# Issuing gathered rows behind a tile's residual instead of ahead of it, on GpSimd of one Trainium2 core

## The chip, the cores and the metric

The kernel runs on one core of a Trainium2 chip. A core has TensorE (PE in the profile, with PEld for its weight loads), VectorE (DVE), ScalarE (ACT), GpSimd (POOL) and SyncE (SP), each with its own stream of instructions, and 16 DMA engines. The engines meet only at semaphores. The metric is the device time of one execution in microseconds, the median of three runs: 542.43 us for the kernel before (542.24 to 544.14).

## The reference

There are 8 batches of 1024 nodes with 128 features each, and an adjacency matrix per batch. For each node the features of its first 25 neighbours (by index) are reduced by a maximum; a node with at most 25 neighbours takes the larger of that and zero. The node's own features and this aggregate go through one linear layer with a bias and a relu, the node's features are added (the residual), and the row is normalised.

```python
mask = A != 0
scores = jnp.where(mask, -jnp.arange(N), -inf)
vals, idx = jax.lax.top_k(scores, 25)
feats = jnp.where((vals > -inf)[..., None], jax.vmap(lambda x, i: x[i])(X, idx), -inf)
agg = feats.max(axis=2)
agg = jnp.where((mask.sum(-1) <= 25)[..., None], jnp.maximum(agg, 0.0), agg)
h = jnp.concatenate([X, agg], axis=-1)
out = relu(einsum('bnf,fo->bno', h, W) + b)
result = layernorm(x + out)
```

## The kernel before

The nodes of a batch are cut into eight tiles of 128. Tiles 1 to 7 have few neighbours per block of 128 columns, so TensorE does their selection: ScalarE makes a mask of the adjacency tile, a DMA transposes it, TensorE ranks the neighbours, one-hot matrices are built by VectorE (`hot`, L861) and ScalarE, TensorE multiplies them with the features, split into three bf16 parts (`pair`, L1184), VectorE takes the maximum out of PSUM (`part`, L866; `agg_t`, L1016), and TensorE does the linear layer (`misc`, L1230 and L1233). ScalarE then takes the relu (`relu_sb`, L719), GpSimd adds the node's features (`y_sb`, L590, the residual), and ScalarE normalises one batch later.

Tile 0 has nodes with many neighbours and goes another way. VectorE searches the 25 indices a batch ahead, GpSimd finishes them (`g_idx`, L534 to L545) and then issues 25 indirect DMAs, called rows here (`g_feat`, L509): row k brings the k-th neighbour of all 128 nodes from the HBM to SBUF, 64 KB each. VectorE reduces the rows in three phases as they land: rows 0 to 9 at L976 in tile 4, rows 10 to 19 at L978 at the start of tile 5, and rows 20 to 24 at L982 in tile 6, each behind a wait on that phase's DMA semaphore (`s_g0`).

All engines walk through the same loop: 8 batches, and in each the steps s = 1 to 7, one per tile. Each engine's order is the order in which its code is written; there is no scheduler. GpSimd's order in a step is set by `step` at L592: the rows of that step (`gather0`, L523, with the limits in `GATHERS`, L513), the residual of the tile before (`residual`, L586, which waits for the relu), in step 4 also `split_rest` (L495, eight subtractions `x_rest` that ScalarE's `x_part`, L685, waits for) and in step 6 `split_low` (L501), then `redo` (L563), which loads a level from memory, branches and steps some semaphores. In step 1 the residuals of the preceding batch's tiles 0 and 7 stand there. In step 7 `index0` (L530) makes the next batch's indices. `relu_sb` has two buffers, so ScalarE's relu of a tile waits for the residual two tiles earlier (L718).

Of the kernel before, what the change touches and what calls it, by code (L numbers as in the profile page):

```python
# [28 lines left out]
K = 25  # L29
# [71 lines left out]
def build(nc, x, adj, W, b, out):  # L101
# [37 lines left out]
    with ctx:  # L139
# [229 lines left out]
        def following(i, q):  # L369
            return (i, 1) if q == 0 else (i + 1, 0)  # L370

        def preceding(i, q):
            return (i, 0) if q == 1 else (i - 1, 1)

        def is_first(i, q):
            return isinstance(i, int) and i == 0 and q == 0
# [76 lines left out]
        def _(pool):  # L453
# [35 lines left out]
            def wait(semaphore, value):  # L489

                pool.wait_ge(semaphore, value)
                pool.nop(nofuse=True)


            def split_rest(i, q):  # L495
                wait(s_high, 2 * i + q + 1)
                for t in range(NT):
                    pool.tensor_tensor(x_rest[:, t], x_sb[:, q, t], x_part[:, q, 0, t], ALU.subtract).then_inc(s_rest, 1)  # L498

            def split_low(i, q):  # L500
                wait(s_mid, 2 * i + q + 1)  # L501
                for t in range(NT):
                    pool.tensor_tensor(x_part[:, q, 2, t], x_rest[:, t], x_part[:, q, 1, t], ALU.subtract  # L503
                                       ).then_inc(s_split, 1)

            def gather(w, signal_of, ks):
                for k in ks:
                    signal = signal_of(k)
                    pool.indirect_dma_start(  # L509
                        out=g_feat[w][:, k, :], out_offset=None, in_=x_rows,  # L510
                        in_offset=bass.IndirectOffsetOnAxis(ap=g_idx[w][:, k:k + 1], axis=0)).then_inc(signal, 16)

            GATHERS = (0, 6, 12, 18, 21, K)  # L513

            def phase_signal(k):

# [6 lines left out]
            def gather0(i, q, s):  # L523
                if s == 1:
                    wait(s_idx0, 2 * i + q + 1)
                    if not is_first(i, q):
                        wait(s_g0max, 2 * i + q)
                gather(0, phase_signal, range(GATHERS[s - 1], GATHERS[s]))

            def index0(batch, bp):  # L530

                val, pick, step = g_val[0], g_pick[0], 3 * (batch - 1)
                wait(s_ex, SEARCH * (batch + 1))
                pool.tensor_scalar(first0[:, :], val[:, 0:1], 0.0, val[:, 0:1], ALU.is_equal, ALU.add).then_inc(s_index, 1)  # L534
                pool.wait_ge(s_index, step + 1)
                pool.tensor_scalar(pick[:, :], val[:, 0:K], 0.0, first0[:, :], ALU.is_equal, ALU.mult).then_inc(s_index, 1)
                pool.tensor_scalar(g_bound[0][:, bp, 0:1], val[:, K:K + 1], 0.0, -BIG, ALU.is_gt, ALU.mult
                                   ).then_inc(s_bound, 1)
                pool.tensor_scalar(g_bound[0][:, bp, 1:2], val[:, 0:1], 0.0, None, ALU.is_gt).then_inc(s_bound, 1)
                pool.wait_ge(s_vp, batch)  # L540
                pool.tensor_scalar(viol[:, 1, MT - 1, MISSED:], eighth[:, :], val[:, K:K + 1], None, ALU.is_gt).then_inc(s_missed, 1)
                pool.wait_ge(s_index, step + 2)
                pool.tensor_tensor(pick[:, :], pick[:, :], val[:, 0:K], ALU.add).then_inc(s_index, 1)
                pool.wait_ge(s_index, step + 3)
                pool.tensor_scalar(g_idx[0][:, :], pick[:, :], -1.0, row_base[:, batch:batch + 1], ALU.mult, ALU.add  # L545
                                   ).then_inc(s_idx0, 1)
# [16 lines left out]
            def redo(i, q, s):  # L563
                again = 2 if s == MT else 1
                if s == 1:
                    wait(s_level, 2 * i + q + 1)
                lv = pool.value_load(level[0:1, q, s - 1:s], min_val=0, max_val=LEVELS)
                with pool.If(lv > 0):
                    with pool.If(lv == LEVELS):
                        remake(i, q, s, redo_no(i, q, s))  # L570
                        if s == MT:
                            remake(i, q, 0, redo_no(i, q, s) + 1)
                    with pool.Else():
                        pool.sem_inc(s_fadj, again)
                        pool.sem_inc(s_fg, again)
                with pool.Else():
                    pool.sem_inc(s_xpair, EXTRA)
                    pool.sem_inc(s_ft, again)
                    pool.sem_inc(s_hotx, 1)
                    pool.sem_inc(s_xused, EXTRA)  # L580
                    pool.sem_inc(s_fidx, again)
                    pool.sem_inc(s_fagg, again)
                    pool.sem_inc(s_fadj, again)
                    pool.sem_inc(s_fg, again)

            def residual(i, q, t):  # L586

                n = NT * (2 * i + q) + ORDER[t]
                wait(s_relu, n + 1)
                pool.tensor_tensor(y_sb[:, q, t], relu_sb[:, ORDER[t] % 2], x_sb[:, q, t], ALU.add).then_inc(s_y, 1)  # L590

            def step(i, q, last):  # L592
                ni, nq = following(i, q)
                pi, pq = preceding(i, q)
                for s in range(1, NT):
                    if s < len(GATHERS):
                        gather0(i, q, s)
                    if s > 1:
                        if s == 2 and not (isinstance(i, int) and i == 0):
                            wait(s_store[q], 16 * i)  # L600
                        residual(i, q, s - 1)
                    elif not is_first(i, q):
                        residual(pi, pq, 0)
                        residual(pi, pq, MT)
                    if s == 4 and not last:
                        split_rest(ni, nq)
                    if s == 6 and not last:
                        split_low(ni, nq)
                    redo(i, q, s)
                    if s == MT and not last:  # L610
                        index0(2 * i + q + 1, nq)
# [29 lines left out]
            split_low(0, 0)  # L641
            split_bias()
            run(step)
            residual(B // 2 - 1, 1, 0)
            residual(B // 2 - 1, 1, MT)
# [725 lines left out]
```

## Time and profile before

| what | us |
|---|---|
| median of three runs | 542.43 |
| the profiled execution | 546.19 |
| its span, first to last instruction | 544.5 |
| TensorE busy | 492.3 (90%) |
| VectorE busy | 493.2 (91%) |
| ScalarE busy | 398.0 (73%) |
| GpSimd busy | 306.5 (56%) |
| of that, the 200 gathered rows (L509) | 195.3 |
| mean granted TensorE clock | 0.981 |

TensorE and VectorE are both near full, GpSimd is not. A busy time is an average over stages with different limits; which engine's wait ends last in a stretch is read from the waits and the chain. GpSimd's busy time holds the making of a row's DMA, not the movement of its data.

### The profile page before, as it was taken

The page shows a single profiled execution, that of the slowest core. Times are in us where ns is not written, and L with a number is a line of the kernel's source. Part 1 is how long each engine was busy: PE and PEld are TensorE (multiplying, and loading weights), DVE is VectorE, ACT ScalarE, POOL GpSimd, SP SyncE. Part 2 cuts the span into 40 slices and gives each one's busy share as a digit, 9 for nine tenths or more (in the row PEclk, how much of TensorE's full clock was granted, in tenths as well). Part 3 has the DMA queues.
Part 4 walks back from the last instruction along what each step waited for, and adds up shares of the span by engine and source line. Part 5 has one row for each costly group of instructions (what it writes and reads, how often), then busy time and mean ns, then how long its engine had stood idle before and what let it go on. Part 6 is the DMA issues. An engine that isn't in the chain of part 4 may idle for free.

```text
span 544.5 us, 14085 instructions
## 1 busy us (share of the span) xinstructions
PE 492.3 (90%) x4600; PEld 345.4 (63%) x4600; DVE 493.2 (91%) x1100; ACT 398.0 (73%) x762; POOL 306.5 (56%) x512
## 2 busy tenths in 40 slices
PE   3786999899998999999998999989998999989991
PEld 2444677567775677566774577657764777657761
DVE  3786999999999999999997999999998999998994
ACT  5843477649994799858994789957996599745854
POOL 3744465557645775457635584557836476557700
PEclk9998999999999999999998999999998999999997
DMA  7673354466737555675536554676676752111102
GB/s 266 184 195 100 85 138 130 130 167 124 143 101 178 148 148 128 155 176 131 143 100 166 147 142 101 138 191 152 123 112 159 173 118 65 40 34 51 48 2 78
DMA packets 84455, 69.52 MB, mean 128 GB/s; under 512 B 56291, under 2 KB 72934, under 8 KB 84326
## 3 DMA queue, kind: packets, MB, share of 16 engines
q1 hardware_dynamic: 77926, 54.93, 41.9%
q0 software_dynamic: 6400, 13.12, 9.0%
q8 instruction: 50, 0.82, 0.7%
q14 instruction: 79, 0.65, 0.4%
HBM read 50.99 MB, written 4.19 MB: 101 GB/s over the span
## 4 chain that ended last, share of the span: by engine, by line
DVE 40%; PE 34%; issue 12%; DVEq 9%; ACT 3%; DMA 1%; POOL 0%; SPq 0%; ACTq 0%; POOLq 0%
PE pair L1184 28%; DVE part L866 19%; DVE hot L861 6%; DVEq L974 5%; DVE agg_t L1016 3%; DVE hot_high L861 2%; DMA adj_sb<-in_adj 1%; PE p_V L1167 1%; DVEq L1120 1%; DVEq L1055 1%; PE misc L1230 1%; DVE g_feat L982 1%; PE p_V L1224 1%; PE misc L1233 1%; DVEq L1032 1%
## 5 line engine op out<-in xcount | busy, mean ns | idle before, releaser
L1184 PE MATMUL pair<-hot,x_part 128*128 128x128 bf16 (+3 forms) x3120 | 401.5, 278 | 14.0 <-DVE part L866 8.0
L1184 PEld LDWEIGHTS pair<-hot,x_part 128*128 128x128 bf16 x3120 | 242.8, 98 | 127.4 <-issue 25.0
L866 DVE TENSOR_REDUCE part<-pair 128x128 f32<-128x1024 f32 (+1 forms) x256 | 279.0, 1099 | 21.8 <-PE pair L1184 19.0
L509 POOL DMA_INDIRECT g_feat<-in_x,g_idx x200 | 195.3, 977 | 84.3 <-issue 70.8
L590 POOL TENSOR_TENSOR y_sb<-relu_sb,x_sb 128x128 f32<-128x128 f32 x64 | 32.0, 500 | 119.4 <-ACT relu_sb L719 118.9
L665 ACT ACTIVATE V<-p_V 128x512 bf16<-128x512 f32 x98 | 57.6, 588 | 39.1 <-PE p_V L1167 39.1
L861 DVE TENSOR_SCALAR hot<-V 128x1024 bf16<-128x1024 bf16 x224 | 78.3, 371 | 0.0
L693 ACT ACTIVATE hot<-V,first_bias 128x1024 bf16<-128x1024 bf16 x56 | 64.0, 1143 | 17.7 <-PE pair L1184 17.7
L708 ACT ACTIVATE hot<-distance,one 128x1024 bf16<-128x1024 bf16 x56 | 64.0, 1143 | 0.2
L701 ACT ACTIVATE distance<-V,second_bias 128x1024 bf16<-128x1024 bf16 x56 | 63.7, 1137 | 0.0
L658 ACT ACTIVATE mask<-adj_sb 128x1024 bf16<-128x1024 uint32 x56 | 58.8, 1051 | 6.2 <-DMA adj_sb<-in_adj 6.2
L719 ACT ACTIVATE relu_sb<-misc 128x128 f32<-128x128 f32 x64 | 17.4, 272 | 50.0 <-PE misc L1233 50.0
L1016 DVE TENSOR_REDUCE agg_t<-part 128x128 f32<-128x512 f32 (+2 forms) x56 | 42.0, 750 | 0.0
L1167 PE MATMUL p_V<-maskT,rank_bf 128*128 128x512 bf16 x98 | 37.4, 381 | 3.2 <-ACT V L665 3.1
L1184 PE MATMUL pair<-hot_high,x_part 128*128 128x128 bf16 (+1 forms) x312 | 36.9, 235 | 0.0
L498 POOL TENSOR_TENSOR x_rest<-x_sb,x_part 128x128 f32<-128x128 f32 x64 | 30.0, 502 | 8.7 <-ACT x_part L681 8.7
L1184 PEld LDWEIGHTS pair<-hot_high,x_part 128*128 128x128 bf16 x312 | 26.5, 98 | 7.5
L503 POOL TENSOR_TENSOR x_part<-x_rest,x_part 128x128 bf16<-128x128 f32 x64 | 27.2, 459 | 2.3 <-ACT x_part L685 2.3
L1230 PE MATMUL misc<-w_sb,xt_sb 128*128 128x128 f32 x128 | 28.1, 301 | 0.0
L1233 PE MATMUL misc<-w_sb,agg_t 128*128 128x128 f32 x128 | 25.6, 281 | 2.3 <-DVE agg_t L1016 2.1
L674 ACT ACTIVATE xt_sb<-p_V 128x512 f32<-128x512 f32 x16 | 9.6, 598 | 24.5 <-PE p_V L1224 24.5
L1178 PEld LDWEIGHTS misc<-ones_bf,maskT 128*128 128x128 bf16 x448 | 19.7, 98 | 11.4 <-issue 3.9
(108 smaller groups left out, 444.7 us busy)
## 6 DMA issues: line engine op xcount, KB each, us to landing
adj_sb<-in_adj SPq DMA_DIRECT2D x56, 512.0 KB
g_adj<-in_adj SPq DMA_DIRECT2D x8, 512.0 KB
x_sb<-in_x SPq DMA_DIRECT2D x8, 512.0 KB, 4.7
out<-y_sb SPq DMA_DIRECT2D x7, 512.0 KB, 5.4
g_feat<-in_x,g_idx POOLq DMA_INDIRECT x200
maskT<-mask SPq DMA_TRANSPOSE x49
out<-y_sb SPq DMA_DIRECT2D x1, 256.0 KB, 2.3
w_sb<-in_W SPq DMA_DIRECT2D x1, 128.0 KB, 6.2
```

Of the source, the lines that this page charges most:

```text
L509: pool.indirect_dma_start(out=g_feat[w][:, k, :], out_offset=None, in_=x_rows, in_offset=bass.IndirectOffsetOnAxis(ap=g_idx[w][:, k:k + 1] ...
L658: nc.scalar.activation(mask[:, par(q, s)], adj_sb[:, par(q, s)].bitcast(U32), ACT.Sign).then_inc(s_mask, 1)
L665: nc.scalar.activation(V[:, q, s - 1, 4 * h:4 * h + 4], p_V[:, :].rearrange("p (b i) -> p b i", i=P), ACT.Copy).then_inc(s_V, 1)
L693: nc.scalar.activation(hot[:, par(q, s), 0], V[:, q, s - 1], ACT.Relu, bias=first_bias[:, 0:1], scale=-1.0).then_inc(s_hot1, 1)
L701: nc.scalar.activation(distance[:, :, :], V[:, q, s - 1], ACT.Square, bias=second_bias[:, 0:1]).then_inc(s_distance, 1)
L708: nc.scalar.activation(hot[:, par(q, s), 1], distance[:, :, :], ACT.Relu, bias=one[:, 0:1], scale=-1.0).then_inc(s_hot2, 1)
L861: dve.tensor_scalar(dst, V[:, q, s - 1, 0:blocks], float(r + 1 - MARK), None, ALU.is_equal).then_inc(s_hot, 1)
L866: dve.tensor_reduce(part[:, par(q, s), :, p], slots_of(q, s, p).rearrange("f k i -> f i k"), AX.X, ALU.max).then_inc(s_used, 1)
L1016: dve.tensor_reduce(agg_t[:, par(q, s)], part[:, par(q, s), :, 0:COUNT[s]], AX.X, ALU.max).then_inc(s_agg, 1)
L1167: pe.matmul(p_V[:, :], rank_bf[:, :], maskT[:, par(q, s), h * N // 2:(h + 1) * N // 2], start=True, stop=True).then_inc(s_Vp, 1)
L1184: last = pe.matmul(dst, x_part[:, q, part_no, kb], one_hot, start=(first and part_no == 0), stop=(final and part_no == PARTS - 1))
L1230: pe.matmul(p_out, xt, w_sb[:, 0], start=False, stop=False)
```

## The change

Two things change, both on GpSimd alone. The 25 rows of a batch are cut 7, 7, 6, 3 and 2 over steps 1 to 5, where they were cut 6, 6, 6, 3 and 4. And in steps 2 to 5 a step's rows stand behind the residual of that step, where they stood ahead of it; in step 1 they still stand ahead of the two residuals of the preceding batch. The waits in `gather0` and `residual`, the number of instructions and their sizes are the same.

```diff
-            GATHERS = (0, 6, 12, 18, 21, K)
+            GATHERS = (0, 7, 14, 20, 23, K)
...
                 for s in range(1, NT):
-                    if s < len(GATHERS):
-                        gather0(i, q, s)
                     if s > 1:
                         if s == 2 and not (isinstance(i, int) and i == 0):
                             wait(s_store[q], 16 * i)
                         residual(i, q, s - 1)
-                    elif not is_first(i, q):
+                    if s < len(GATHERS):
+                        gather0(i, q, s)
+                    if s == 1 and not is_first(i, q):
                         residual(pi, pq, 0)
                         residual(pi, pq, MT)
```

The first place is GpSimd in steps 1 and 2 of the second batch. `g_feat` is a row's gather, `y_sb` a residual, and the load of `level` is the beginning of `redo`. Before:

```order
L545 TENSOR_SCALAR g_idx<-g_pick,row_base 128x25
L509 DMA g_feat<-in_x,g_idx 128x128 x6
L590 TENSOR_TENSOR y_sb<-relu_sb,x_sb 128x128 x2
L567 TENSOR_LOAD level
...
L509 DMA g_feat<-in_x,g_idx 128x128 x6
L590 TENSOR_TENSOR y_sb<-relu_sb,x_sb 128x128
L567 TENSOR_LOAD level
```

The same place with the change:

```order
L545 TENSOR_SCALAR g_idx<-g_pick,row_base 128x25
L509 DMA g_feat<-in_x,g_idx 128x128 x7
L590 TENSOR_TENSOR y_sb<-relu_sb,x_sb 128x128 x2
L567 TENSOR_LOAD level
...
L590 TENSOR_TENSOR y_sb<-relu_sb,x_sb 128x128
L509 DMA g_feat<-in_x,g_idx 128x128 x7
L567 TENSOR_LOAD level
```

One row moved ahead of the two old residuals, and the seven rows of step 2 now follow the residual of tile 1.

The second place is GpSimd in steps 4 and 5 of the same batch, where `x_rest` is `split_rest`. Before:

```order
L509 DMA g_feat<-in_x,g_idx 128x128 x3
L590 TENSOR_TENSOR y_sb<-relu_sb,x_sb 128x128
L498 TENSOR_TENSOR x_rest<-x_sb,x_part 128x128 x8
L567 TENSOR_LOAD level
...
L509 DMA g_feat<-in_x,g_idx 128x128 x4
L590 TENSOR_TENSOR y_sb<-relu_sb,x_sb 128x128
```

With the change:

```order
L590 TENSOR_TENSOR y_sb<-relu_sb,x_sb 128x128
L509 DMA g_feat<-in_x,g_idx 128x128 x3
L498 TENSOR_TENSOR x_rest<-x_sb,x_part 128x128 x8
L567 TENSOR_LOAD level
...
L590 TENSOR_TENSOR y_sb<-relu_sb,x_sb 128x128
L509 DMA g_feat<-in_x,g_idx 128x128 x2
```

`split_rest` stands right behind three rows now, and the last two rows stand behind the residual of tile 4. On the other four engines the order is the same, row for row.

## Rows read from the trace of the kernel before

**Rows 1.** Page: the gathers' DMA queue (packets, MB, share); the chain's share by engine.
```profile
q0 software_dynamic: 6400, 13.12, 9.0%
...
DVE 40%; PE 34%; issue 12%; DVEq 9%; ACT 3%; DMA 1%; POOL 0%; SPq 0%; ACTq 0%; POOLq 0%
```
**Rows 2.** Waits, whole span: who waited for whom, total us, times, longest.
```profile
POOL y_sb L590 <- ACT relu_sb L719: 118.9, 34, 7.9
...
ACT row_work L780 <- POOL y_sb L590: 0.6, 1, 0.6
```
**Rows 3.** Timeline of GpSimd, fourth batch: start us, us, what, [idle before].
```profile
239.35 0.95 POOL L509 DMA_INDIRECT g_feat<-in_x,g_idx  x1 [1.71 <-issue]
...
245.60 0.95 POOL L509 DMA_INDIRECT g_feat<-in_x,g_idx  x1 [0.30 <-issue]
...
260.19 3.86 POOL L498 TENSOR_TENSOR x_rest<-x_sb,x_part 128x128 f32<-128x128 f32 x8
...
268.00 0.94 POOL L509 DMA_INDIRECT g_feat<-in_x,g_idx  x1 [0.30 <-issue]
268.95 0.47 POOL L590 TENSOR_TENSOR y_sb<-relu_sb,x_sb 128x128 f32<-128x128 f32 x1
```
**Rows 4.** Timeline of ScalarE, fourth batch: the relus of tiles 1 to 4, then x_part.
```profile
241.50 0.28 ACT L719 ACTIVATE relu_sb<-misc 128x128 f32<-128x128 f32 x1
...
252.02 0.27 ACT L719 ACTIVATE relu_sb<-misc 128x128 f32<-128x128 f32 x1
...
259.37 0.26 ACT L719 ACTIVATE relu_sb<-misc 128x128 f32<-128x128 f32 x1
...
266.91 0.27 ACT L719 ACTIVATE relu_sb<-misc 128x128 f32<-128x128 f32 x1
...
269.55 1.05 ACT L685 ACTIVATE x_part<-x_rest 128x1024 bf16<-128x1024 f32 x1
```
**Rows 5.** Timeline of VectorE, fourth batch, steps 5 and 6.
```profile
264.27 0.81 DVE L978 TENSOR_TENSOR g_feat<-g_feat 128x640 f32<-128x640 f32 x1
...
266.47 0.55 DVE L861 TENSOR_SCALAR hot<-V 128x1024 bf16<-128x1024 bf16 x2
...
268.33 0.18 DVE L861 TENSOR_SCALAR hot<-V 128x128 bf16<-128x128 bf16 x1
268.43 0.53 DVE L861 TENSOR_SCALAR hot_high<-V 128x128 bf16<-128x128 bf16 x1
...
274.49 0.82 DVE L982 TENSOR_TENSOR g_feat<-g_feat 128x640 f32<-128x640 f32 x1
275.23 0.81 DVE L861 TENSOR_SCALAR hot<-V 128x1024 bf16<-128x1024 bf16 x2
```
**Rows 6.** DMA queues, 268.94 to 274.40 us: packets, MB, share of 16 engines.
```profile
q0 software_dynamic: 64, 0.13, 7.6%
```
**Rows 7.** DMA queues, 270.90 to 274.40 us: q1 first, q0 has no row.
```profile
q1 hardware_dynamic: 679, 0.17, 22.7%
...
```
**Rows 8.** Timeline of GpSimd, sixth batch: the last row ahead of 380.20 us.
```profile
379.15 0.95 POOL L509 DMA_INDIRECT g_feat<-in_x,g_idx  x1 [0.30 <-issue]
```
**Rows 9.** DMA queues, 380.20 to 382.50 us, sixth batch.
```profile
q0 software_dynamic: 32, 0.07, 11.3%
```
**Rows 10.** All 200 rows of line 509: duration ns min/median/max, first and last start.
```profile
L509 POOL DMA_INDIRECT g_feat<-in_x,g_idx x200: 940/947/1513, 31.9 to 514.6; - x100
```
**Rows 11.** Timeline of TensorE, step 1 of two batches: start us, us, [idle before].
```profile
164.26 0.81 PE L1184 MATMUL pair<-hot,x_part 128*128 128x512 bf16 x3 [1.80 <-DVE part L866]
...
165.12 2.75 PE L1184 MATMUL pair<-hot,x_part 128*128 128x512 bf16 x12
...
287.84 1.03 PE L1184 MATMUL pair<-hot,x_part 128*128 128x512 bf16 x3 [2.12 <-DVE part L866]
...
289.10 4.05 PE L1184 MATMUL pair<-hot,x_part 128*128 128x512 bf16 x12
```
**Rows 12.** Windows: busy us (PE, PEld, DVE, ACT, POOL), granted clock, DMA share, GB/s.
```profile
288.00:291.40 3.40, 3.40 (x10) 1.24 (x9) 1.62 (x3) 1.74 (x3) 2.54 (x3) 0.54 0.81 238
```

## The prediction

> **What bounds the kernel now.** I read the chain that ended last first, then the list of waits, then one batch in order of time, the fourth (227 to 288 us), on GpSimd, ScalarE and VectorE. The chain is VectorE and TensorE in turn, 40% and 34%, and GpSimd has no share of it [rows 1]. The waits say the same from the other side: GpSimd waits 118.9 us for relus, and the only wait of another engine for a residual is 0.6 us, once, near the end [rows 2]. The reader should also see what is absent: in the whole list VectorE never waits for GpSimd or for a gathered row. So neither thing that the change moves, residual or row, sets an end today. What can change the time is what the new order makes late, or what it makes collide.
>
> **The change part by part.**
>
> Count: 200 rows and 64 residuals before and after, nothing added. So GpSimd's busy time stays, and the sum is made of waits and collisions only.
>
> The residuals of tiles 1 to 4 come earlier, by up to a step's rows. Nobody waits for them [rows 2], so this is worth 0. In step 1 a seventh row, 1.25 us, stands ahead of the preceding batch's tile-0 residual. The step length of a row comes from five steps between 239.35 and 245.60 us [rows 3], 1.25 us each, of which 0.95 is the row and 0.30 the pause. That residual's reader is the relu of tile 1, which comes at 241.50 us [rows 4], far behind step 1's rows: 0.
>
> The rows of steps 2 to 5 come later, because the residual now waits for its relu in front of them. I walk through the fourth batch.
> - Step 2: the relu of tile 1 ends at 241.78 [rows 4], the residual takes 0.47 [rows 3] and, with some 0.15 to 0.3 for starting, the seven rows run from 242.7 to 251.2 (six steps of 1.25 and 0.95). Before, this step's rows began at 239.35.
> - Step 3: the relu of tile 2 ends at 252.29, its residual at 252.9, six rows run from 253.2 to 260.4.
> - Step 4: the relu of tile 3 ended at 259.63, so the residual goes at 260.4, without a wait, and three rows run from 261.05 to 264.5. Then `split_rest`, 3.86 us [rows 3], to 268.4.
> - Step 5: the relu of tile 4 is long done (267.18), the residual ends at 268.9, and two rows run from 269.05 to 271.25. Before, the last row's issue ended at 268.94, so it is 2.3 us later.
> `redo` needs GpSimd's sequencer alone. Its whole cost showed where it followed a residual that had been waited for (1.71 us ahead of 239.35 [rows 3]); it now stands behind queued rows, which cover it. That gives GpSimd idle time back that nobody waits for: 0.
>
> Three readers could be late. VectorE's second phase at 264.27 [rows 5] needs row 19, whose issue ends at 260.4: 3.9 us for landing. ScalarE's `x_part` at 269.55 [rows 4] needs `split_rest`, done at 268.4 instead of 264.05 [rows 3]: 1.1 us of cover left. VectorE's third phase at 274.49 [rows 5] needs the last row, whose issue ends at 271.25: 3.2 us left. All of it hangs on the distance from the relu of tile 2 to the third phase, 22.5 us here.
>
> What does landing take? A row is 32 packets (6400 for the 200 [rows 1]). The last row's issue ends at 268.94 [rows 3], 64 packets, two rows' worth, move behind it, and from 270.90 on that queue moves none [rows 6, 7], so the last row landed within 1.9 us. A slow case: a row's issue ends at 380.10 in the sixth batch, and in the 2.3 us from 380.20 its queue moves 32 packets, one row's worth [rows 8, 9], where 64 moved in under 2 us above; a row can then be 2.4 us or more on its way. So landing takes from under 1.9 to over 2.4 us, against a cover of 3.2 and 3.9. I take no stall: 0, with 1 us in each of 8 batches as the other end, 8 us.
>
> Collisions on VectorE's side: where GpSimd is at work, a one-hot instruction of VectorE is sometimes longer. In step 5 the gathers went beside a pair at 0.55 us and a small one at 0.53, where its like took 0.18 just before; a pair at 275.23, beside a residual and the subtractions of `split_low`, took 0.81 [rows 5]. With the change, `split_rest` (seven times) takes the place of gathers in step 5. If every pair goes from 0.55 to 0.81, that is 7 x 0.26 = +1.8 us; if each small one goes from 0.53 back to 0.18, it is 7 x 0.35 = -2.5 us. Since GpSimd still works through most of the step, I take a little on the side of the subtractions, +0.1 us a batch, +0.7 us.
>
> Here the Trainium skill has a rule that speaks against the change. The trace first: 200 rows took 0.94 to 1.51 us each, with a median of 0.95 [rows 10], under whatever VectorE was doing. The page "SBUF — State Buffer", section "SBUF: two separate sides", says that GpSimd cannot write the descriptors of a DMA while VectorE holds the port that they share, and gives about 620 ns alone against about 3100 ns overlapped. By that price the two last rows would each be some 2.5 us late, and VectorE would stall; by the trace's longest row they are 0.57 us late each. The trace decides here for the mild case, and the stall stays as a rival below.
>
> The sum: 546.19 (the profiled execution, 1.7 us of it around its span) + 0 + 0 + 0.7 = 546.9 us. The profiled execution stands 3.76 us above the median of the runs, so for the median I add the same 0.7: 543.1 us.
>
> **The rivals.**
>
> The last rows land late, slower. VectorE stands in order at L982, and everything behind it, the reductions that free TensorE's buffers included, waits with it. It decides once the last row lands more than 3.2 us behind the end of its issue, or GpSimd is that much later than I worked out. For it: two of the longest rows, 2 x 0.57 us [rows 10], leave 2.1 us, less than the slow landing. Against it: the typical row is 0.95, and the measured landing in this very place is under 1.9. Its price is 0.8 to 1 us in each of 8 batches, 543.1 + 6.4 = 549.5 us.
>
> `split_rest` ends behind 269.55, and ScalarE stands at `x_part` with the next tile's one-hots behind it. For it: only 1.1 us of cover. Against it: lateness of ScalarE reaches VectorE only through TensorE, which is ahead of VectorE in these steps (it waits 1.8 to 2.1 us for VectorE at the seam [rows 11]). Price 0.5 us in 7 batches, 546.6 us.
>
> The clock, faster. At the seam from step 7 to step 1 TensorE waits for VectorE. After a wait of 1.80 us the next twelve matmuls took 2.75 us; after 2.12 us they took 4.05 [rows 11], with a granted clock of 0.54 [rows 12], nearly the lower of the two levels (1.2 of 2.4 GHz). Such a fall costs 4.05 - 2.75 = 1.3 us. If VectorE's collisions shrink by the full 2.5 us and such a fall goes, the time is 542.43 - 2.5 - 1.3 = 538.6 us. For it: the same seam ran at either level in this one execution, so small shifts could decide it. Against it: the change does nothing in step 7, where this wait is made. One fall more is +1.3 us, inside the likeliest case.
>
> **How the numbers follow.** No stall: 0.75, with a range of its own from 539.9 (-2.5) to 544.9 (+0.7, a further +0.5 and one fall more). Late rows 0.10, late `x_part` 0.05, clock and collisions 0.10. A difference under 0.5%, 2.7 us, cannot be told from no change here, so the borders are 539.7 and 545.1. Faster is the last rival, 0.10. Slower is the late rows, 0.10, and most of the late `x_part`, 0.03. The rest, 0.77, is no change. The range from 540.0 to 546.3 leaves out the late rows and the clock rival, together about 0.2.
>
> **What would show it right or wrong.** Right: VectorE still has no wait for a row or GpSimd; L982 starts at the same distance from the relu of tile 2 (22.5 us); the last two rows start behind `split_rest`, about 17 us behind that relu; `x_part` follows its predecessor on ScalarE without idle time. Wrong: idle time of VectorE ahead of L978 or L982; ScalarE idle ahead of L685; the one-hots of step 5 at another mean by more than 0.2 us; another number of stretches at the lower clock. The forecast as a whole falls if the median leaves 539.7 to 545.1.

## The result, and the profile after

The changed kernel takes 554.44 us in the median (551.32 to 555.54, 8 runs) against 542.83 (541.49 to 544.31, 8 runs) of the kernel before on the same chip: a ratio of 1.0207 with a 95% interval from 1.0183 to 1.0230. It is slower by 11.6 us. The forecast was 543.1 us, its range ended at 546.3, and neither of the two slower rivals was the cause. The two profiled executions have spans of 553.4 and 544.5 us, 8.9 us apart, at nearly the same mean granted clock (0.976 and 0.981); the profiled execution of the kernel before took 546.19 us, 3.4 above its median, so the two profiles show 8.9 of the 11.6 us.

First the page of the kernel after: the chain's shares by engine, then three groups (busy us, mean ns of one | idle time ahead).

```profile
DVE 38%; PE 37%; issue 11%; DVEq 8%; ACT 3%; DMA 1%; POOL 0%; SPq 0%; ACTq 0%; POOLq 0%
...
L866 DVE TENSOR_REDUCE part<-pair 128x128 f32<-128x1024 f32 (+1 forms) x256 | 278.8, 1099 | 20.0 <-PE pair L1184 17.3
...
L861 DVE TENSOR_SCALAR hot<-V 128x1024 bf16<-128x1024 bf16 x224 | 87.1, 409 | 0.0
...
L498 POOL TENSOR_TENSOR x_rest<-x_sb,x_part 128x128 f32<-128x128 f32 x64 | 27.6, 464 | 9.1 <-ACT x_part L681 9.0
```

The same groups of VectorE and of GpSimd's subtractions in the kernel before:

```profile
L861 DVE TENSOR_SCALAR hot<-V 128x1024 bf16<-128x1024 bf16 x224 | 78.3, 371 | 0.0
...
L498 POOL TENSOR_TENSOR x_rest<-x_sb,x_part 128x128 f32<-128x128 f32 x64 | 30.0, 502 | 8.7 <-ACT x_part L681 8.7
```

Three things are to be seen. GpSimd still has no share of the chain, as in [rows 1]. The one-hots of line 861 are 8.8 us longer in sum, with the same count and shapes. And GpSimd's subtractions became 2.4 us shorter: part of the time went from one engine to the other, and VectorE lost more than GpSimd got back. The reductions of line 866 did not move (279.0 us before, from the same list).

The waits of the kernel after (total us, times, longest):

```profile
POOL y_sb L590 <- ACT relu_sb L719: 144.3, 41, 16.9
...
PE pair L1184 <- DVE part L866: 14.4, 15, 2.1
...
ACT row_work L780 <- POOL y_sb L590: 0.6, 1, 0.6
```

The last line is the same as in [rows 2]: nobody else waits for a residual. VectorE's list again has no wait for a gathered row. What grew most besides GpSimd's own waiting is TensorE's wait for VectorE, from 8.0 to 14.4 us, and ScalarE's wait for TensorE ahead of the relu, from 50.0 to 58.2.

Where the time went is seen in the lengths of the steps, taken from the start of one L1016 of VectorE (it closes a tile) to the next. Step 5 runs from a batch's fourth L1016 to its fifth; there are seven such steps with a `split_rest` in them.

| step 5, us | batches 1 to 7 |
|---|---|
| before | 7.31, 7.25, 7.05, 7.31, 7.31, 7.31, 7.25 |
| after | 8.05, 7.82, 9.76, 7.82, 8.07, 9.89, 7.82 |

The sum of the differences is 8.4 us of the span's 8.9. The other steps nearly cancel. Step 6 is 1.5 us longer in sum: the residual and `split_low` begin earlier and lie beside other one-hots (0.68 us instead of 0.42 in the first batch). Step 4 is 0.5 us shorter, and step 1 is 1.4 us longer over four batches and 1.4 us shorter in one; it comes up again below. In step 5 of the third batch the difference is 2.7 us at once. VectorE there, in the kernel after (start us, us, what):

```profile
205.45 0.81 DVE L978 TENSOR_TENSOR g_feat<-g_feat 128x640 f32<-128x640 f32 x1
206.19 0.41 DVE L861 TENSOR_SCALAR hot<-V 128x1024 bf16<-128x1024 bf16 x1
206.52 1.21 DVE L866 TENSOR_REDUCE part<-pair 128x128 f32<-128x1024 f32 x1
207.66 3.26 DVE L861 TENSOR_SCALAR hot<-V 128x1024 bf16<-128x1024 bf16 x2
```

and GpSimd in the same stretch:

```profile
205.55 1.54 POOL L509 DMA_INDIRECT g_feat<-in_x,g_idx  x1 [0.30 <-issue]
207.11 3.12 POOL L498 TENSOR_TENSOR x_rest<-x_sb,x_part 128x128 f32<-128x128 f32 x8
210.20 0.63 POOL L590 TENSOR_TENSOR y_sb<-relu_sb,x_sb 128x128 f32<-128x128 f32 x1
```

The two one-hots at 207.66, a large and a small one, take 3.26 us where such a pair took 0.55 [rows 5]. Its first one was 2.86 us long (0.41 at 206.19) and ended just behind GpSimd's eight subtractions, which began 0.55 us ahead of it and ran through without a break, 3.12 us. VectorE has no idle time there: its instruction had begun, and took seven times as long as its like.

### The profile page after: what moved, and what is told of

Read it like the earlier page. It is cut to its first block, busy times and chain, and to the rows that moved or that the text cites. A ratio compares the mean times of both kernels' runs of the same rounds, so it can differ in the third digit from the quotient of the medians.

```text
span 553.4 us, 14085 instructions
## 1 busy us (share of the span) xinstructions
PE 490.9 (89%) x4600; PEld 344.2 (62%) x4600; DVE 503.8 (91%) x1100; ACT 398.4 (72%) x762; POOL 308.5 (56%) x512
## 4 chain that ended last, share of the span: by engine, by line
DVE 38%; PE 37%; issue 11%; DVEq 8%; ACT 3%; DMA 1%; POOL 0%; SPq 0%; ACTq 0%; POOLq 0%
PE pair L1184 30%; DVE part L866 17%; DVE hot L861 7%; DVEq L974 5%; DVE agg_t L1016 2%; DVE hot_high L861 2%; DMA adj_sb<-in_adj 1%; PE p_V L1167 1%; DVEq L1055 1%; PE misc L1230 1%; DVE g_feat L982 1%; PE p_V L1224 1%; DVEq L1120 1%; PE misc L1233 1%; DVE found L928 1%
## 5 line engine op out<-in xcount | busy, mean ns | idle before, releaser
L1184 PE MATMUL pair<-hot,x_part 128*128 128x128 bf16 (+3 forms) x3120 | 399.8, 278 | 23.2 <-DVE part L866 14.4
L866 DVE TENSOR_REDUCE part<-pair 128x128 f32<-128x1024 f32 (+1 forms) x256 | 278.8, 1099 | 20.0 <-PE pair L1184 17.3
L590 POOL TENSOR_TENSOR y_sb<-relu_sb,x_sb 128x128 f32<-128x128 f32 x64 | 33.7, 526 | 144.6 <-ACT relu_sb L719 144.3
L861 DVE TENSOR_SCALAR hot<-V 128x1024 bf16<-128x1024 bf16 x224 | 87.1, 409 | 0.0
L719 ACT ACTIVATE relu_sb<-misc 128x128 f32<-128x128 f32 x64 | 17.4, 272 | 58.2 <-PE misc L1233 58.2
L1016 DVE TENSOR_REDUCE agg_t<-part 128x128 f32<-128x512 f32 (+2 forms) x56 | 42.0, 750 | 0.0
L498 POOL TENSOR_TENSOR x_rest<-x_sb,x_part 128x128 f32<-128x128 f32 x64 | 27.6, 464 | 9.1 <-ACT x_part L681 9.0
L503 POOL TENSOR_TENSOR x_part<-x_rest,x_part 128x128 bf16<-128x128 f32 x64 | 29.0, 487 | 2.3 <-ACT x_part L685 2.3
L674 ACT ACTIVATE xt_sb<-p_V 128x512 f32<-128x512 f32 x16 | 9.6, 597 | 22.5 <-PE p_V L1224 20.9
```

The costliest lines, as they stand in the source:

```text
L861: dve.tensor_scalar(dst, V[:, q, s - 1, 0:blocks], float(r + 1 - MARK), None, ALU.is_equal).then_inc(s_hot, 1)
L866: dve.tensor_reduce(part[:, par(q, s), :, p], slots_of(q, s, p).rearrange("f k i -> f i k"), AX.X, ALU.max).then_inc(s_used, 1)
L1016: dve.tensor_reduce(agg_t[:, par(q, s)], part[:, par(q, s), :, 0:COUNT[s]], AX.X, ALU.max).then_inc(s_agg, 1)
L1184: last = pe.matmul(dst, x_part[:, q, part_no, kb], one_hot, start=(first and part_no == 0), stop=(final and part_no == PARTS - 1))
```

## The experiments

Theory A was formed from this comparison: the loss is VectorE held up by the eight subtractions of `split_rest`, which the change moved from the end of step 4 to beside the one-hots of step 5. Its rivals: the new counts of rows, the residuals' new place, or the rows being late. The expectations of the first group use letters for these, and A is this theory. Kernels from e4 on can have other line numbers by a few (a one-hot of L861 is L862, L864, L865, L867 or L871 there, and L976 and L978 shift alike).

### First group: which part of the change

**e1_order.** The changed order with the old counts.

```diff
-            GATHERS = (0, 7, 14, 20, 23, K)
+            GATHERS = (0, 6, 12, 18, 21, K)
```

> The order alone: rows behind the residual in steps 2 to 5, with the old counts 6, 6, 6, 3 and 4. Theory A (the eight subtractions of split_rest now run beside the large one-hots of step 5 on VectorE, and the two lock each other out): split_rest stands as late as in the changed kernel, so the one-hots lose as much as there (about 8 us over seven batches), and on top rows 19 and 24 are issued later than there, so VectorE may wait for them up to 1 us a batch: 554 to 562 us. Theory B (the loss comes from the new counts, 7 rows in steps 1 and 2): 542 to 545 us.

Measured: 574.92 us, ratio 1.0602 [1.0578, 1.0626]. All theories missed. With the old counts row 19, which L978 needs, is issued in step 4, behind that step's residual, and not in step 3 as in the changed kernel, and the trace has the wait that the prediction feared (VectorE's waits, then one L978):

```profile
DVE g_feat L978 <- DMA g_feat<-in_x,g_idx: 15.2, 8, 2.7
```
```profile
276.14 2.77 DVE L978 TENSOR_TENSOR g_feat<-g_feat 128x640 f32<-128x640 f32 x1 [1.65 <-DMA g_feat<-in_x,g_idx]
```

So the rows can be late, here 15.2 us in eight waits, and the counts of the change prevent just that. But L978 also takes 2.77 us instead of 0.81: in all seven batches it met the subtractions and did not end before they had.

**e2_counts.** The old order with the new counts.

```diff
-            GATHERS = (0, 6, 12, 18, 21, K)
+            GATHERS = (0, 7, 14, 20, 23, K)
```

> The counts alone: 7, 7, 6, 3 and 2 rows, ahead of the residual as before. Theory A: split_rest begins within 1 us of where it began before, so nothing is lost: 541 to 546 us. Theory B (the counts): 552 to 556 us, near the changed kernel's 554.4.

Measured: 557.57 us, ratio 1.0284 [1.0243, 1.0325]. A's number missed too, though `split_rest` still stands at the end of step 4. VectorE and GpSimd in the fourth batch:

```profile
266.29 3.60 DVE L976 TENSOR_TENSOR g_feat<-g_feat 128x640 f32<-128x640 f32 x1
```
```profile
264.70 0.96 POOL L509 DMA_INDIRECT g_feat<-in_x,g_idx  x1 [0.30 <-issue]
265.68 0.46 POOL L590 TENSOR_TENSOR y_sb<-relu_sb,x_sb 128x128 f32<-128x128 f32 x1
266.09 3.11 POOL L498 TENSOR_TENSOR x_rest<-x_sb,x_part 128x128 f32<-128x128 f32 x8
```

It is the same loss at another instruction: L976, 0.81 us alone, took 3.42 to 3.80 us in four batches. So it isn't the one-hots of step 5 as such. In the kernel before, L976 meets the subtractions too, in all seven batches, and there GpSimd gave way: the eight took 3.86 us [rows 3], not 3.1, and L976 at most 1.05.

**e3_rest_first.** The changed kernel with `split_rest` ahead of step 4's three rows, so off step 5.

```diff
+                    if s == 4 and not last:
+                        split_rest(ni, nq)
                     if s < len(GATHERS):
                         gather0(i, q, s)
...
-                    if s == 4 and not last:
-                        split_rest(ni, nq)
```

> The changed kernel with one thing undone: in step 4 split_rest stands ahead of the three rows, behind the residual. The rows stay as late as in the changed kernel, or later. Theory A: split_rest is back beside the end of step 4, the one-hots of step 5 get their time back, 542 to 547 us. Theory C (the lateness of the rows themselves, by their DMA traffic or by VectorE waiting for them): no gain, 553 to 557 us.

Measured: 560.33 us, ratio 1.0336 [1.0306, 1.0366]; missed. Step 5 did get its time back (7.04 us in all seven batches), and step 4 lost more: L976 was 3.39 to 3.83 us long in five of seven batches.

**e4_rest_late.** The kernel before, with `split_rest` behind the first three rows of step 5.

```diff
-                    if s < len(GATHERS):
+                    if s == 5:
+                        gather(0, phase_signal, range(GATHERS[4], GATHERS[4] + 3))
+                        if not last:
+                            split_rest(ni, nq)
+                        gather(0, phase_signal, range(GATHERS[4] + 3, K))
+                    elif s < len(GATHERS):
                         gather0(i, q, s)
...
-                    if s == 4 and not last:
-                        split_rest(ni, nq)
```

> The kernel before with one thing done: split_rest stands behind the first three rows of step 5, so that it begins about where it does in the changed kernel, while residuals stand behind the rows as before and rows 0 to 23 are not later. Theory A: the one-hots of step 5 are long again, 550 to 556 us. Theory C: 542 to 545 us.

Measured: 560.19 us, ratio 1.0332 [1.0302, 1.0363]. The direction is A's, the size above it: a one-hot of 2.47 to 2.49 us in all seven batches. So moving this one chain makes the kernel before slower than the whole change does, without a residual or a count being touched. (The last row stands behind the chain there; VectorE has no wait for a row in its trace.)

### Second group: the chain's length and its work

**e9_after_thin.** The changed kernel with the subtractions cut to 8 of 128 columns; `x_rest` is set to zero once at the start, so the rest of the low parts of x is left out.

```diff
-                    pool.tensor_tensor(x_rest[:, t], x_sb[:, q, t], x_part[:, q, 0, t], ALU.subtract).then_inc(s_rest, 1)
+                    pool.tensor_tensor(x_rest[:, t, :8], x_sb[:, q, t, :8], x_part[:, q, 0, t, :8], ALU.subtract).then_inc(s_rest, 1)
```

> The changed kernel, with each x_rest subtraction cut from 128 columns to 8 (the other columns of x_rest stay 0, so the low parts of x are left out), with its place, its count and its signals kept. Theories chain and work: VectorE's one-hots of step 5 keep 0.42 us, the step falls to about 7.1 us, and the time is 541 to 546 us. Theory rows: the step stays at 7.8 to 9.9 us and the time at 552 to 556 us.

Measured: 545.45 us, ratio 1.0032 [0.9998, 1.0067]. Step 5 is 7.14 to 7.25 us and the longest one-hot 686 ns (the row gives ns min/median/max):

```profile
L862 DVE TENSOR_SCALAR hot<-V x224: 178/414/686, 26.9 to 522.6; 128x1024 bf16<-128x1024 bf16 x64, 128x256 bf16<-128x256 bf16 x32, 128x896 bf16<-128x896 bf16 x16
```

In the changed kernel the longest was 2867 ns. Residuals, counts and rows stand in the list as in the changed kernel here, so they account for at most 0.3%, which this comparison cannot tell from nothing (e10 and the next section can), and the subtractions for the rest.

**e5_gaps, e6_before_gaps, e7_counts_gaps.** A wait for each subtraction ahead of the next, in the changed kernel, in the kernel before, and in e2_counts.

```diff
                 for t in range(NT):
                     pool.tensor_tensor(x_rest[:, t], x_sb[:, q, t], x_part[:, q, 0, t], ALU.subtract).then_inc(s_rest, 1)
+                    pool.wait_ge(s_rest, NT * (2 * i + q) + t + 1)
```

> The changed kernel, but GpSimd waits for each of its eight x_rest subtractions to finish before it issues the next. Theory chain (what costs the time is that the eight subtractions follow one another without a break, so that a VectorE instruction that loses the shared port to the first can lose it to all eight): a one-hot can lose no more than one subtraction, 0.42 us, the 2.86 us one-hot is gone, step 5 falls from 7.8 to 9.9 us to about 7.3 to 8.0, and the time is 544 to 549 us. Theory work (VectorE loses what the subtractions take, broken up or not): VectorE loses as much as before, 552 to 557 us. Theory rows (the rows issued later, not the subtractions): 554 to 558 us, since GpSimd's list becomes longer by the waits.

> The kernel before with the same wait behind each x_rest subtraction. Theory chain: VectorE's L976 lost only some tenths of a us beside the chain there, so there is little to win or lose: 540.5 to 544 us. Theory work: the same. If the longer list of GpSimd (eight waits for a finished instruction, some 1 to 2 us a batch) reaches x_part or the last rows, 546 us or more.

> The kernel before with rows in counts of 7, 7, 6, 3 and 2 ahead of the residuals (557.6 us as it stood) and the wait behind each x_rest subtraction. Theory chain: the 3.4 to 3.8 us of L976 in four batches fall to at most 1.3 us, that is some 10 to 12 us back: 543 to 549 us. Theory work: no more than 3 us back, 554 to 558 us. Theory counts (the division of the rows as such): 555 to 559 us.

Measured: 561.02 us, ratio 1.0299 [1.0211, 1.0387]; 550.45 us, ratio 1.0103 [1.0035, 1.0171]; 549.89 us, ratio 1.0107 [1.0069, 1.0145]. In the 21 batches no VectorE instruction beside the subtractions lost more than 0.36 us, and e7 has 7.7 us of e2's loss back, 0.9 us short of theory chain's range. But e5's time missed every theory and e6's missed theory chain's: the waits make the chain 0.6 to 1.5 us longer in these two. In e6 step 6 goes from 9.5 to 10.1 us to 10.3 to 11.3: GpSimd's later work lies beside other one-hots there, and VectorE waits 2.2 us, in three waits, for the last rows. So its case of 546 us or more came. In e5 the residual behind the chain starts late as well, and VectorE does wait for rows there (GpSimd's residual of the fourth batch, then VectorE's wait):

```profile
278.08 0.46 POOL L591 TENSOR_TENSOR y_sb<-relu_sb,x_sb 128x128 f32<-128x128 f32 x1 [1.81 <-issue]
```
```profile
DVE g_feat L983 <- DMA g_feat<-in_x,g_idx: 7.7, 7, 2.8
```

This is the prediction's late-rows rival, brought about by two or three microseconds more on GpSimd. This cure takes GpSimd's time, and moved the loss elsewhere.

### Third group: where the chain stands

**e10_before_thin.** The same cut in the kernel before.

```diff
-                    pool.tensor_tensor(x_rest[:, t], x_sb[:, q, t], x_part[:, q, 0, t], ALU.subtract).then_inc(s_rest, 1)
+                    pool.tensor_tensor(x_rest[:, t, :8], x_sb[:, q, t, :8], x_part[:, q, 0, t, :8], ALU.subtract).then_inc(s_rest, 1)
```

> The kernel before with each x_rest subtraction cut from 128 columns to 8 (the other columns of x_rest stay 0, so the low parts of x are left out). Theory lockout: in before the subtractions cost VectorE only what L976 and a few one-hots lose, 0.1 to 0.3 us a batch, so 538 to 543 us, and within 1% of the changed kernel cut in the same way (545.5 us): the move of the rows by itself is then worth little either way. Theory rows: 538 to 541 us, with the cut changed kernel more than 1% above it.

Measured: 542.16 us, ratio 0.9978 [0.9943, 1.0012]: as expected. The kernel before pays next to nothing for its subtractions; the changed kernel pays some 9 us (554.4 against 545.45). Cut against cut, e9 stands about 0.5% or 3 us above e10 (1.0032 against 0.9978): a small part of the loss is not the subtractions'.

**e11_interleave and e12_row_earlier.** The changed kernel with the chain set between step 4's rows as 4, 3 and 1, or whole, one row earlier.

```diff
...
-                    if s < len(GATHERS):
+                    if s == 4:
+                        a = 0
+                        for k, z in zip(range(GATHERS[3], GATHERS[4]), (4, 7, 8)):
+                            gather(0, phase_signal, [k])
+                            if not last and z > a:
+                                split_rest(ni, nq, a, z)
+                            a = z
+                    elif s < len(GATHERS):
                         gather0(i, q, s)
```

(e12 has `(0, 8, 8)` in place of `(4, 7, 8)`.)

> The changed kernel, its eight x_rest subtractions set between the three rows of step 4: four behind the first row, three behind the second, one behind the third, so that in the fourth batch they would fall at 267.9 to 269.4, 270.8 to 272.0 and 273.1 us, beside VectorE's reductions of a PSUM bank, and the two rows beside its L978 and its one-hots. No work is added to GpSimd. Theory lockout: no chain is longer than four subtractions (1.6 us) and it mostly meets reductions: step 5 falls from 7.8 to 9.9 us to 7.1 to 7.6 us, and the time is 541.5 to 547 us. Theory rows: nothing changes for the rows, 552 to 556 us.

> The changed kernel with the x_rest chain one row earlier, unbroken, between the second and the third row of step 4 (it would start at about 269.2 us in the fourth batch, just ahead of L978 at 269.66). Theory lockout, with a chance outcome at each meeting: L978, 0.81 us when left alone, meets the chain's first or second subtraction in all seven batches, and in some of them waits for the whole chain: several L978 of 3.3 to 3.8 us, the one-hots behind it then undisturbed; 548 to 562 us. If what starts first always wins, L978 is either 3.3 to 3.8 us in all seven batches (558 to 563 us) or never above 1.2 us (544 to 549 us). Theory rows: 552 to 556 us with L978 near 0.8 us.

Measured: 553.90 us, ratio 1.0188 [1.0153, 1.0223], and 562.15 us, ratio 1.0352 [1.0314, 1.0389]. e11 missed theory lockout's range and lies in theory rows', but the one wait for a row in its trace is 1.1 us, and the one-hots show the loss: in five of seven batches its middle group, three subtractions straight behind a row, held a one-hot to the group's end, 1.56 to 1.69 us. The fourth batch (GpSimd, then VectorE):

```profile
270.34 0.96 POOL L510 DMA_INDIRECT g_feat<-in_x,g_idx  x1 [0.16 <-issue]
271.32 1.20 POOL L499 TENSOR_TENSOR x_rest<-x_sb,x_part 128x128 f32<-128x128 f32 x3
```
```profile
271.13 1.68 DVE L867 TENSOR_SCALAR hot<-V 128x1024 bf16<-128x1024 bf16 x1
```

In e12 L978 waited for the end of the seventh subtraction in all seven batches (2.77 to 3.37 us long, somewhat less than foretold), at offsets from 0.04 to 0.65 us behind the chain's start. That is the expectation's case "what starts first always wins", against the outcome in the kernel before, where GpSimd also starts first (by 0.23 to 0.51 us) and VectorE gets in seven times of seven. Offset alone therefore does not decide: in e2_counts L976 begins 0.20 us behind the chain in three batches, and loses 2.79 us in two of them and 0.15 in the third.

### Fourth group: what stands ahead of the chain

The traces show one difference. In the kernel before, GpSimd has just waited for ScalarE's relu when residual and chain begin (0.56 to 1.98 us of waiting in the seven batches). In the batches that lose a whole chain, row and chain, or row, residual and chain, follow one another with at most 0.03 us between them. Theory backlog says that this decides: a chain that follows straight on other GpSimd work holds VectorE out to its end, that is its seventh or eighth subtraction; one that starts from a wait lets it in after one subtraction.

**e13_after_drain, e14_earlier_drain, e15_counts_drain.** One column is filled and waited for ahead of the chain, in the changed kernel, in e12 and in e2.

```diff
...
             def split_rest(i, q):
                 wait(s_high, 2 * i + q + 1)
+                pool.memset(drained[:, :], 0.0).then_inc(s_drain, 1)
+                wait(s_drain, 2 * i + q + 1)
                 for t in range(NT):
```

> The changed kernel, and ahead of each x_rest chain GpSimd fills one column of a spare tile and waits for that to finish, so that the chain starts from a wait and no longer straight behind a gathered row. Nothing else is altered; the chain itself has no breaks. Theory backlog (a chain that follows straight on other GpSimd work holds VectorE out to its end; one that starts from a wait lets VectorE in after one subtraction): no one-hot over 1 us, where the changed kernel has two of 2.86 us, so 4 to 5 us less: 547 to 551 us. Theory chance (each meeting has an outcome of its own, whatever stood ahead): 552 to 557 us, with one-hots of some 2.9 us in one to three batches.

> The changed kernel with the chain one row earlier, where L978 waited for the chain's end in all seven batches (562.2 us), and the same fill and wait ahead of the chain. Theory backlog: L978 loses no more than one subtraction, 0.81 to 1.15 us in all seven batches instead of 2.77 to 3.37, and the time is 545 to 551 us. Theory chance: L978 of 2.7 us or more in at least four batches, 555 to 563 us.

> The kernel before with 7, 7, 6, 3 and 2 rows ahead of the residuals, where L976 took 3.4 to 3.8 us in four batches (557.6 us), and the fill and wait between the residual and the chain. Theory backlog: L976 no longer than 1.2 us in any batch, 543 to 548 us. Theory chance: L976 over 3 us in three to five batches, 553 to 559 us.

Measured: 548.54 us, ratio 1.0095 [1.0063, 1.0127]; 552.23 us, ratio 1.0159 [1.0101, 1.0216]; 548.43 us, ratio 1.0070 [1.0036, 1.0104]. Theory backlog's instructions came as it said: in the 21 batches none lost more than 0.33 us to the chain. Two of the three times lie just above its range, by 1.2 and 0.4 us. e12 without the fill, fourth batch, VectorE and then GpSimd:

```profile
272.83 2.86 DVE L984 TENSOR_TENSOR g_feat<-g_feat 128x640 f32<-128x640 f32 x1
```
```profile
271.33 0.94 POOL L510 DMA_INDIRECT g_feat<-in_x,g_idx  x1 [0.30 <-issue]
272.28 3.69 POOL L499 TENSOR_TENSOR x_rest<-x_sb,x_part 128x128 f32<-128x128 f32 x8
```

e14, the same with the fill, VectorE and then GpSimd:

```profile
268.46 0.81 DVE L988 TENSOR_TENSOR g_feat<-g_feat 128x640 f32<-128x640 f32 x1
269.20 0.65 DVE L871 TENSOR_SCALAR hot<-V 128x1024 bf16<-128x1024 bf16 x1
```
```profile
267.90 0.11 POOL L500 MEMSET drained<- 128x1 f32 x1
268.16 4.08 POOL L503 TENSOR_TENSOR x_rest<-x_sb,x_part 128x128 f32<-128x128 f32 x8
```

In both, VectorE begins some 0.3 to 0.6 us behind GpSimd. Without the fill it takes 2.86 us, with it 0.81, and GpSimd's eight take 4.08 us. The one-hot behind it at 0.65 instead of 0.41 is what a meeting still costs, less than one subtraction.

**e16_rest_behind_rows.** The kernel before, with the chain between the third row of step 4 and its residual, so that it follows on a row.

```diff
+                    if s == 4 and not last:
+                        split_rest(ni, nq)
                     if s > 1:
...
-                    if s == 4 and not last:
-                        split_rest(ni, nq)
```

> The kernel before with one thing moved: the x_rest chain stands between the third row of step 4 and that step's residual, so that it follows straight on a row and no longer on a wait for ScalarE; it would start near 258.7 us in the fourth batch, beside L861's pair of one-hots at 258.72, and end near 261.8, past L976 at 260.58. Theory backlog: VectorE waits to the chain's end in nearly every batch, 1 to 3 us each: 550 to 563 us. Theory chance or theory rows: in some batches 0.3 us, in some the whole chain: 543 to 551 us.

Measured: 556.71 us, ratio 1.0211 [1.0151, 1.0271], inside backlog's range. VectorE and GpSimd, fourth batch:

```profile
266.08 3.77 DVE L861 TENSOR_SCALAR hot<-V 128x1024 bf16<-128x1024 bf16 x2
```
```profile
265.08 0.95 POOL L509 DMA_INDIRECT g_feat<-in_x,g_idx  x1 [0.30 <-issue]
266.05 3.12 POOL L498 TENSOR_TENSOR x_rest<-x_sb,x_part 128x128 f32<-128x128 f32 x8
```

In four batches the chain was first and the one-hot lost 2.3 to 3.0 us; in the other three VectorE's instruction was already running when the chain arrived, and lost at most 0.4. That is less than "nearly every batch".

Over all kernels with the whole chain: where it follows straight on GpSimd's other work, VectorE waited to the end of the seventh or eighth subtraction in 36 of 48 batches. By who began first: the chain did in 35, and VectorE waited to its end in 32 of these (2 of 2 in the changed kernel; 7, 2 of 3, 3 of 5, 7 in e1 to e4; 7 in e12; 4 in e16). In four batches of e2 and e3 L976 had begun up to 0.41 us ahead of the chain, beside the residual, and waited as long. In the other nine VectorE's instruction had begun ahead of the chain, and lost at most 0.4 us. Where the chain starts from a wait, VectorE waited to its end in none of 29 batches (7 in before, 1 in e2, 21 in e13 to e15), and in 18 of them the chain began first. A second chain says the same: the eight subtractions of `split_low` in step 6 stand behind a residual ahead of which GpSimd was idle for 0.76 us or more, and in seven batches of each of the 17 kernels no one-hot and no reduction of gathered rows beside them lost more than 0.34 us.

## Why the prediction was wrong

The step that failed is "Collisions on VectorE's side". It said +0.7 us with bounds of -2.5 and +1.8, and the runs put some 9 us there: 554.4 us with the subtractions, 545.45 with them cut, 8.4 us of it read in the lengths of step 5. The place was right (`split_rest` takes the place of gathers in step 5), the upper end was wrong. It was made from the nearest row, a pair at 0.81 instead of 0.55 us, as though a meeting could cost one small amount. The row that would have given the other end was in the prediction itself: the chain's 3.86 us [rows 3] against the 3.1 us of an undisturbed one (seven starts 0.385 us apart and a last 0.42) shows that one engine stands still while the other works. Who stands still can change sides, and then the price is the length of what one runs into: up to some 3 us in each of 7 batches, an upper end of +21 us by this estimate. The undisturbed chain stands in the trace of the kernel before as well: the very first one, which meets nothing, takes 3.12 us. So VectorE and GpSimd meet in one more place than the semaphores.

The loss at the subtractions has two parts. Two batches lost a whole chain (2.45 us each by their one-hots). The other five lose 0.23 to 0.29 us at each of three one-hots, at most one subtraction each. In the two, the row straight ahead of the chain began 0.10 and 0.25 us behind L978 and took 1.54 and 1.40 us, so that the chain came behind L978 and met the large one-hot; in the five, L978 was still running when the chain began. With the fill no whole chain is lost and fewer one-hots meet a subtraction, and 554.4 falls to 548.5 us; with the meetings gone as well it is 545.45.

A smaller term was put at 0 without a look at VectorE: the seventh row of step 1, which was priced by the residual's reader alone. Two short instructions of VectorE stand there. In the kernel before:

```profile
L1046 DVE TENSOR_SCALAR vsum<-vsum 1x14 f32<-1x14 f32 x8 | 1.3, 163 | 0.6
L1048 DVE SCALAR_TENSOR_TENSOR level<-vsum 1x7 int32<-1x7 f32 x8 | 1.2, 154 | 0.6
```

and in the kernel after:

```profile
L1048 DVE SCALAR_TENSOR_TENSOR level<-vsum 1x7 int32<-1x7 f32 x8 | 2.4, 302 | 0.6
...
L1046 DVE TENSOR_SCALAR vsum<-vsum 1x14 f32<-1x14 f32 x8 | 1.8, 222 | 0.6
```

In four batches L1048 takes 0.45 us instead of 0.15, beside the residual that the seventh row pushed there. The two lines together take 2.5 us in each of the six kernels with the old counts and 4.2 to 4.7 in each of the eleven with the new ones, e9 (4.7) and e10 (2.5) among them. So the counts by themselves lengthen VectorE's work by some 2 us, of which 1.4 us are seen in the length of step 1 of the changed kernel. That is a good part of what e9 still loses to the kernel before (2 us, with an interval from 0 to 3.6) or to e10 (3 us); the rest stays open.

The Trainium skill has the mechanism in "SBUF — State Buffer", section "Who interferes with whom": VectorE and GpSimd share a pair of ports as an exclusive lock, an instruction of VectorE with two SBUF inputs contends with a GpSimd instruction that reads SBUF, a `tensor_scalar` can contend in its two-port modes, and `tensor_reduce` never contends. The trace agrees: L976 and L978 (two inputs) and the one-hots (`tensor_scalar`) lose, and the reductions of L866 keep 278.8 us of 279.0. That a port is what they share is the Trainium skill's account; the runs show who waits, and for how long. The prediction used this page of the Trainium skill for the gathers' descriptors and not for the subtractions, where it mattered. The section "SBUF: two separate sides" lets whichever starts first keep the pair for the whole instruction. That price fits the kernel before, where GpSimd started first and L976 lost at most 0.24 us, less than one subtraction (0.385 us from start to start). It does not fit L984 of e12, which waited to the end of the seventh, 2.86 us instead of 0.81; there the measurement decides.

The other steps, in the fourth batch after:

```profile
257.90 0.46 POOL L590 TENSOR_TENSOR y_sb<-relu_sb,x_sb 128x128 f32<-128x128 f32 x1 [1.28 <-ACT relu_sb L719]
258.56 0.96 POOL L509 DMA_INDIRECT g_feat<-in_x,g_idx  x1 [0.21 <-issue]
...
265.79 0.46 POOL L590 TENSOR_TENSOR y_sb<-relu_sb,x_sb 128x128 f32<-128x128 f32 x1
...
270.35 3.52 POOL L498 TENSOR_TENSOR x_rest<-x_sb,x_part 128x128 f32<-128x128 f32 x8
...
275.70 0.94 POOL L509 DMA_INDIRECT g_feat<-in_x,g_idx  x1 [0.30 <-issue]
```

ScalarE's relu of tile 2 and its `x_part`, the rows that answer to [rows 4]:

```profile
257.48 0.27 ACT L719 ACTIVATE relu_sb<-misc 128x128 f32<-128x128 f32 x1
...
275.01 1.05 ACT L685 ACTIVATE x_part<-x_rest 128x1024 bf16<-128x1024 f32 x1
```

and VectorE's third phase, which answers to [rows 5]:

```profile
280.39 0.83 DVE L982 TENSOR_TENSOR g_feat<-g_feat 128x640 f32<-128x640 f32 x1
```

- Residuals of tiles 1 to 4 earlier, worth 0: held. Nobody waits for them.
- The walk through GpSimd's list: held. Counted from the end of the relu of tile 2, the chain was to end at +16.1 and the last row's issue at +19.0 us; they end at +16.1 (273.87 - 257.75) and +18.9 (276.64 - 257.75).
- `x_part`: held. It starts 1.14 us behind the chain's end (1.1 foretold), and ScalarE has no wait there.
- Late rows: did not come in this kernel. The last row has 3.75 us to L982 (3.2 foretold). e1 and e5 show that the rival is real, at 15.2 and 7.7 us.
- L982 at 22.5 us behind the relu of tile 2: it is 22.9 us here (280.39 - 257.48), and more where a whole chain was lost.
- The clock rival: its gain was not seen in the time, but one of its falls did go. The granted clock in step 1 of the fifth and the seventh batch was 0.92 and 0.88 before (part of each stretch at the lower level, 1.2 of 2.4 GHz), and 0.89 and 1.00 after; step 1 of the seventh is 1.4 us shorter for it, near the 1.3 us foretold.
- Of the signs named for "wrong", the one-hots of step 5 came: over seven batches with five each their mean went from 333 to 543 ns. The number of falls of the clock changed too, by that one.

## What to carry to other kernels

When work of GpSimd is moved, look at which VectorE instructions it will then lie beside, and price a meeting at the whole unbroken run of GpSimd instructions, not at one of them. A run of elementwise GpSimd instructions cost little beside VectorE's reductions (L866 kept its 279 us), and less behind a wait than straight behind other GpSimd work; a tiny instruction and a wait for it, 0.26 us, did for that in three kernels. A kernel whose chain starts from a wait may owe its time to that, so an order that is "off the critical path" is not free to move.

## What the runs showed of the hardware

The same meeting, at the same offset to 0.01 us, cost 2.79 us twice and 0.15 once. What stood ahead on GpSimd made the difference: straight behind other work and begun first, the chain held VectorE out to its end in 32 of 35 batches, and from a wait in none of 29. An interruption makes the difference last: once the chain has been made to wait for VectorE, each later one-hot beside it lost at most one subtraction (0.23 to 0.29 us, in the changed kernel five batches of five). A gathered row can be held as well: in the kernels before and after, each row that began 0.10 to 0.29 us behind L976 or L978 took 1.34 to 1.54 us instead of 0.95, the longer the sooner it began, so that it ended 1.6 us behind that instruction's start. Why a chain behind other work isn't interrupted, and why three of the 35 were, stays open. No version that was run beats the kernel before; with its subtractions cut the gain would have been 0.2%, within the measurement.
